# Cross-attention: the steps that carry a batch's softmax reciprocals from engine to engine, placed at other heads of the next batch

**Profiler page.** One profiled execution on the slowest core, in us unless ns is written; L12 is line 12 of the kernel. 1 busy time (PEld: TensorE's weight loads), 2 busy tenths in 40 slices (PEclk: granted clock), 3 DMA queues, 4 the chain that ended last, 5 costly groups with the idle time before them and its releaser, 6 DMA issues. The chain is left out here.

```text
span 2058.9 us, 33819 instructions
## 1 busy us (share of the span) xinstructions
PE 1789.4 (87%) x11070; PEld 1121.2 (54%) x11070; DVE 1438.5 (70%) x2729; ACT 1051.4 (51%) x2220; POOL 993.9 (48%) x740
## 2 busy tenths in 40 slices
PE   7957887889899999887988888888689989999799
PEld 4433444445667777544444444444555656665699
DVE  6778999994678888496655555555565448787893
ACT  4776667662788888436545455455322131114342
POOL 1279889881642221026566666666000009764342
PEclk9979999999999999998989989999899999999899
DMA  2034334323676665220456544533840044334640
GB/s 70 1 120 132 131 117 140 125 98 101 151 168 157 167 150 134 84 78 25 152 171 197 187 130 151 186 114 78 292 137 0 1 133 149 113 134 148 224 139 16
DMA packets 138164, 257.47 MB, mean 125 GB/s; under 512 B 30661, under 2 KB 94822, under 8 KB 135318
## 3 DMA queue, kind: packets, MB, share of 16 engines
q1 hardware_dynamic: 120358, 212.16, 34.3%
q0 software_dynamic: 13824, 37.77, 5.8%
q10 hardware_dynamic: 3808, 5.38, 1.1%
HBM read 205.82 MB, written 49.44 MB: 124 GB/s over the span
## 5 line engine op out<-in xcount | busy, mean ns | idle before, releaser
L3148 POOL DMA_INDIRECT moe_y<-ahead,moe_where x144 | 162.7, 1130 | 134.5 <-DVE ahead L3281 104.2
L3211 PE MATMUL moe_up_ps<-moe_w_tile,ahead 128*64 128x352 f32 x1152 | 211.3, 514 | 2.8 <-ACT moe_w_tile L3355 1.8
L2355 POOL TENSOR_TENSOR soft_power<-soft_logit,soft_high 128x1024 f32<-128x1024 f32 x28 | 66.1, 2361 | 291.3 <-DVE soft_high L2429 291.0
L3355 ACT ACTIVATE moe_w_tile<-moe_w 128x1216 f32 x144 | 175.4, 1220 | 24.0 <-issue 20.7
L1692 DVE CUSTOM_DVE_ANT_0 xattn_sm<-xattn_s_ps,wide 112x375 f32<-112x375 f32 x256 | 138.5, 546 | 48.7 <-issue 21.6
L3142 POOL DMA_INDIRECT ahead<-moe_tok,moe_where x144 | 143.1, 994 | 57.1 <-issue 43.0
L1791 ACT ACTIVATE xattn_prob<-xattn_sm,xattn_least 112x375 f32<-112x375 f32 x256 | 153.8, 603 | 9.4 <-DVE xattn_least L1692 8.0
L1023 POOL TENSOR_TENSOR mamba_x_state<-mamba_x_state,mamba_cx_all 128x896 f32<-128x896 f32 x64 | 133.8, 2091 | 26.9 <-DVE mamba_x_state L1081 26.7
L1584 PE MATMUL xattn_pt_ps<-ident,xattn_prob 112*125 112x112 f32 x768 | 128.1, 276 | 14.5 <-ACT xattn_pt L1797 11.7
L1017 POOL TENSOR_TENSOR xn<-mamba_u,mamba_b_all 128x896 f32<-128x896 f32 x64 | 133.7, 2092 | 14.1 <-DMA mamba_b_all<-mamba_b 14.1
L1584 PEld LDWEIGHTS xattn_pt_ps<-ident,xattn_prob 112*125 112x125 f32 x768 | 117.1, 192 | 42.5 <-ACT xattn_prob L1791 18.5
(11 more groups left out here) (454 smaller groups left out, 4348.1 us busy)
## 6 DMA issues: line engine op xcount, KB each, us to landing
moe_w<-moe_w SPq DMA_DIRECT2D x64, 480.0 KB
soft_w<-soft_w SPq DMA_DIRECT2D x16, 1024.0 KB, 7.3
mamba_b_all<-mamba_b SPq DMA_DIRECT2D x32, 448.0 KB
mamba_cx_all<-mamba_c SPq DMA_DIRECT2D x32, 448.0 KB, 3.8
mamba_cy_all<-mamba_c SPq DMA_DIRECT2D x32, 448.0 KB, 4.4
moe_w_tile<-moe_y SPq DMA_DIRECT2D x14, 1024.0 KB, 7.5
soft_logits<-soft_logit SPq DMA_DIRECT2D x28, 512.0 KB, 2.8
soft_logit<-soft_logits SPq DMA_DIRECT2D x14, 1024.0 KB, 5.1
```

Source lines behind the costliest of these rows:

```text
L3148: pool.indirect_dma_start(y_dram, bass.IndirectOffsetOnAxis(ap=where[:, 1, t:t + 1], axis=0), y_sb[:, 2 * s + i], None).then_inc(y_stored[ ...
L3211: mm = pe.matmul(up_ps[n * HALF:(n + 1) * HALF, i, 0:2 * I], xT[:, s % 2, at:at + HALF], w_tile[:, s, i, n, h * 2 * I:(h + 1) * 2 * I], st ...
L3355: place_weights = weight_placer(act, 0, lambda to, src: act.activation(to, src, ACT.Copy))
```

**Starting point.**

- time, median of 3 runs: 2063.01 us (2061.62 to 2067.41)
- the profiled execution: 2060.74 us, span 2058.9 us
- mean granted TensorE clock: 0.948 of full
- busy share of the span: TensorE, VectorE, ScalarE, GpSimd: 87%, 70%, 51%, 48%
- the stretch of cross-attention in the trace: about 550 to 840 us
- in it (290 us), busy: TensorE, VectorE, ScalarE, GpSimd: 270.85, 236.38, 236.60, 83.93 us

**Computes.**

```python
B, Lq, D = x.shape          # 16, 112, 256
H = 16; hd = D // H         # context: 375 rows
q = x @ Wq + bq
k, v = jnp.split(context @ Wkv + bkv, 2, axis=-1)
# ... split into heads, rotate q and k by position
scores = jnp.einsum('bhqd,bhkd->bhqk', q, k) * SCALE
scores = jnp.where(context_mask[:, None, None, :], scores, -jnp.inf)
attn = jax.nn.softmax(scores, axis=-1)
out = jnp.einsum('bhqk,bhkd->bhqd', attn, v)
return out.transpose(0, 2, 1, 3).reshape(B, Lq, H * hd) @ Wo + bo
```

**Modification.** Seven steps carry the reciprocals of batch b-1 during batch b. The first, `invert` at 2 on VectorE, stays, and so does their order. The other six are placed at other heads: the transpose from 3 to 4 and the spreading matmuls from 5 to 8 on TensorE, the copy of the transposed from 3 to 6, the copy of the spread from 6 to 10 and the stored sums from 10 to 14 on ScalarE, the multiplication from 7 to 12 on VectorE. The last batch, whose steps come after the loop, is left as it was.

```diff
--- before.py
+++ after.py
@@ -1624,9 +1624,9 @@
                             n = VALUES_AT.index(h)
                             values(b + 1, 1 - s, n // DH, n % DH)
 
-                        if h == 3 and precedes(b):
+                        if h == 4 and precedes(b):
                             turn_recip(b - 1, 1 - s)
-                        if h == 5 and precedes(b):
+                        if h == 8 and precedes(b):
                             spread_recip(b - 1, 1 - s)
 
                 def queries(n):
@@ -1716,7 +1716,7 @@
                             ahead(b, s, h + 1, copy_probs)
                         if h == 2 and precedes(b):
                             invert(b - 1, 1 - s)
-                        if h == 7 and precedes(b):
+                        if h == 12 and precedes(b):
                             scale_sums(b - 1, 1 - s)
                         if follows(b, 2) and h in ROTATE_AT:
                             rotate_keys(b + 2, ROTATE_AT.index(h))
@@ -1844,11 +1844,11 @@
                             cast_queries(OTHERS + 1 + b, CAST_QUERIES_AT.index(h))
                         if (h + 1) % QUAD == QUAD - 1:
                             ahead(b, s, h + 1, copy_probs)
-                        if h == 3 and precedes(b):
+                        if h == 6 and precedes(b):
                             copy_recip(b - 1, 1 - s)
-                        if h == 6 and precedes(b):
+                        if h == 10 and precedes(b):
                             copy_spread(b - 1, 1 - s)
-                        if h == 10 and precedes(b):
+                        if h == 14 and precedes(b):
                             store_sums(b - 1, 1 - s)
                         if follows(b, 2) and h in CAST_AT:
                             cast_keys(b + 2, CAST_AT.index(h))
```

**Outcome.** About level: a run takes 0.32% more time than it did.

| | before | changed |
|---|---|---|
| time, median | 2063.39 us (2053.31 to 2068.98, 34 runs) | 2069.04 us (2062.86 to 2079.38, 33 runs) |
| span of the profiled execution | 2058.9 us | 2064.2 us |
| mean granted TensorE clock | 0.948 | 0.951 |

The ratio is 1.0032, with an interval of 1.0022 to 1.0042: the kernel is slower by 0.32%, about 6.6 us (the two medians differ by 5.7). The forecast was 4.5 us faster.

A forecast was written before the change was run, and what follows sets the result against it. TensorE was taken to set the pace in cross-attention's steady part, with ScalarE's stall mostly off the path; 0.3 us recovered in each of 15 batches gave 2063.0 - 4.5 = 2058.5 us, range 2050 to 2066.

The forecast's parts named there:

- TensorE sets the pace, it is busy for 57.46 of 60 us: Steady part of cross-attention: TensorE bounds it, so better order can take off at most about 2.5 us in 60.
- The spreading matmuls counted as a gain: End of a batch: with the four spreading matmuls (0.69 us) later, TensorE comes later to its 0.73 us wait for ScalarE.
- 0.3 recovered in each of 15 batches: End of a batch: of TensorE's 0.7 us wait for ScalarE's copy, 0.3 is recovered; 15 x 0.3 is 4.5 us.
- The stall of 29.6 us on ScalarE is not on the path: Head 3, copy of transposed reciprocals: 29.6 us stall goes, mostly off the path, most handed to the head 8 GpSimd wait.
- The way named to the other side, the stored sums at the end of the batch: Head 14 on ScalarE: stored sums (0.66) felt whole, 10 us more less 4.5 gained, 2069 us; chance of slower 0.12.

**Why the prediction was wrong.**

The forecast was 2058.5 us, faster by 4.5; measured was a ratio of 1.0032, slower by 6.6 us. The main cause: the four spreading matmuls (0.69 us of TensorE a batch) were moved from head 5, where VectorE sets the pace and they were free, to head 8, where TensorE does and they cost their time. In a batch of the steady part (from about 610 us of the trace on) that is 0.73 us more, and this one move, made on top of the three late steps (copy of the spread reciprocals, multiplication, stored sums), took the kernel from 1.0002 to 1.0035.

- **"TensorE sets the pace, it is busy for 57.46 of 60 us".** This step failed. It is an average over stretches with different limits. From head 2 to head 6 VectorE has four key rotations beside its usual work and is busy for 5.57 of 5.75 us; TensorE's first matmul for the values of the next batch (head 6) then waits for the last rotation, since it overwrites the keys' PSUM. TensorE was busy for 5.65 of the 5.75 us too, which is why the stretch looked like its own: but 0.69 us of that were movable work that filled a wait. With it gone, TensorE is busy for 4.93 us and the stretch still lasts 5.75. Behind the first value matmul TensorE is busy without a gap, and there the same work lengthened the stretch from 7.57 to 8.32 us. The steady batch went from 18.93 to 19.66 us, 0.73 for 0.69 of work.
- **The spreading matmuls counted as a gain ("comes later to the wait").** This step of the sum has the wrong sign. It took them for movable at no price and expected some of a 0.73 us wait for ScalarE to be hidden behind them. With only the three late steps moved the kernel measured 1.0002; with the spreading matmuls moved from 5 to 8 as well, 1.0035. That one line carries the whole loss and the new wait, 10.9 us in 13 times.
- **"0.3 recovered in each of 15 batches" from ScalarE's lighter order.** That term measured zero. TensorE's wait for ScalarE's copy at the end of a batch was 11.7 us before and after. ScalarE did have 0.33 us less to do ahead of it, but it then met TensorE's last value matmul early and waited for it (0.5 us in all before, 5.7 with the three late steps moved alone). In the steady batches of both kernels ScalarE's issue of the context load came 0.64 or 0.65 us behind the start of that matmul, and TensorE's wait ended 1.93 or 1.94 us behind the issue: it hangs on TensorE's own work ahead of it, so neither an earlier ScalarE nor spreading matmuls placed ahead of that matmul could shorten it.
- **The stall of 29.6 us on ScalarE is not on the path.** Right. It fell to 0.5 us in the changed kernel; a kernel that kept it (27.8 us) with the spreading matmuls moved took 1.0035, as long within the interval as the changed kernel's 1.0032. Where the time would go was wrong: not to the wait for GpSimd's subtraction (5.6 us before, 5.7 after) but to the wait for VectorE's masked scores (5.7 and 27.6).
- **The way named to the other side, the stored sums at the end of the batch.** It gave 2069 us, and 2069.04 was measured: right by chance, wrong in cause. With the stored sums alone moved from 10 to 14 the kernel measured 1.0002.
- **The size.** 0.73 us in 15 batches would be 11 us, and 6.6 were measured. VectorE's mask instruction comes once a batch; its fifteen distances are 304.5 us in the changed kernel and 298.5 before, 6.0 more. The second gives 2.35 of it and the last eleven 7.7; the third and fourth, with 20.3 and 20.3 us against 21.5 and 23.1, take 4.0 back. In these two TensorE's clock differed: the granted clock was 0.92 and 0.85 before and 1.00 in both in the changed kernel, and TensorE was busy for 19.5 and 21.0 us before with what then took it 17.9. From 595 to 600 us it was granted 0.50 (1.2 GHz) before, after it had been busy for 3.07 of the 5 us ahead; the changed kernel had 1.00 there, after 3.46 of 5. With the three late steps alone the two distances were 21.3 and 21.2 us at 0.92, with the spreading matmuls moved as well 20.3 and 20.3 at 1.00. So the move that lost the time also went with a fuller clock in these two batches. Why the clock fell in one order and not in the other stays open; with the first value matmul moved to head 7 as well, it fell in the fourth (0.92, 21.3 us) and not in the third.

That VectorE paces the first stretch is shown, not only argued: 0.65 us of extra matmuls put at head 5 of the changed kernel left it at 5.75 us, and the two stretches, up to ScalarE's issue of the next context load at head 13, at 14.08 us (14.07 without); put at head 8 they made 14.48. Taking the wait of the first value matmul away, by moving that matmul to head 7, gave back only half (1.0017): TensorE then waited at its scores, and its idle time in the two stretches went from 0.82 to 0.30 us, not to the 0.10 of the kernel before. What costs is the idle time, at whichever instruction it falls.

The Trainium skill, on the page "Perfetto Trace Analysis", section "Optimization Strategy", says that the most contended engine may change over a kernel, and that interleaving such regimes can help. The trace agrees, at a scale of 6 us: the kernel before had side work of TensorE in the piece that VectorE paces, and the change took it out. The Trainium skill, on the page "PSUM — Partial Sum Buffer", section "Engine vs sequencer instructions", says that matmuls run in program order and that the queues of the other compute engines are strictly first in, first out. The trace agrees: in the 0.82 us in which the value matmul waited, TensorE started nothing of what stood behind it.

**What to carry to other kernels.**

In a loop of fixed slots, cut one iteration at the waits that tie two engines together, and ask of each piece which engine sets its length; move an engine's work only into pieces that another engine sets. An engine that is 98% busy in a piece can still have room there: look whether the piece ends with its own last instruction or with a wait for somebody else, and whether the work in it has to stand there or only fills. If a wait for another engine ends at the same distance behind the waiting engine's own work in every batch, giving the other engine less to do may change nothing, as here. The stall of an engine with room elsewhere (29.6 us here) was no gain to be had, and spreading a chain of steps out more evenly is no aim in itself. When a sum per batch and the measured time differ (11 and 6.6 us here), compare the granted clock batch by batch.

**What the runs showed of the hardware.**

- The length of a piece can be fixed to the hundredth: from `invert` to the first value matmul the median was 5.75 us in seven of the eight kernels, whatever TensorE had in it (4.93 to 5.65 us of busy time). It was longer in the kernel before where the granted clock fell (6.67 us from 599.31 us on, granted 0.92).
- The context load that ScalarE issues at head 13 is part of the loop: from its issue to TensorE's first key matmul the mean was 3.89 to 3.93 us in five kernels, and up to 4.21 in one; a later landing there lengthened the batch (by 0.33 us with the extra matmuls at head 5).
- Narrow matmuls were not cheap on TensorE: four with 16 rows took 0.69 us with 112 columns and 0.65 with 64, about as much as two with 128 rows and 256 columns (0.61 to 0.70). Right behind the four others, the four with 64 columns added 0.4 us.
- The granted clock can differ between two orders of the same work: 0.85 in the batch from 588 to 611 us before, 1.00 in the batch from 588 to 608 us of the changed kernel.
